# Local attention by blocks of 64 queries: four-head units on 64x64 tiles instead of two-head units with 192 keys

**Trace summary.** One profiled execution on the slowest core, in us unless ns is written; L12 is line 12 of the kernel. 1 busy time (PEld: TensorE's weight loads), 2 busy tenths in 40 slices (PEclk: granted clock), 3 DMA queues, 4 the chain that ended last, 5 costly groups with the idle time before them and its releaser, 6 DMA issues.

```text
span 841.4 us, 12993 instructions
## 1 busy us (share of the span) xinstructions
PE 673.9 (80%) x4514; PEld 406.8 (48%) x4514; DVE 588.3 (70%) x1285; ACT 520.9 (62%) x1237; POOL 237.2 (28%) x233
## 2 busy tenths in 40 slices
PE   6679976776889889858887887677898695779867
PEld 2322232542556556645554554254656543456545
DVE  7882348368998897577787764998454669874564
ACT  4479977654778777144776673745575475565742
POOL 5030040013889789512000000026231000452300
PEclk9689986888555555656999998969999797699998
DMA  9400000000000000000000000000000000000000
GB/s 296 142 1 1 2 2 0 1 0 1 1 2 1 1 2 1 1 0 1 1 2 1 2 2 0 1 0 1 2 2 1 0 1 1 0 2 1 1 1 25
DMA packets 9059, 10.54 MB, mean 13 GB/s; under 512 B 2746, under 2 KB 7844, under 8 KB 8868
## 3 DMA queue, kind: packets, MB, share of 16 engines
q1 hardware_dynamic: 8996, 9.73, 3.5%
HBM read 9.21 MB, written 0.52 MB: 12 GB/s over the span
## 4 chain that ended last, share of the span: by engine, by line
PE 45%; DVE 33%; ACT 9%; issue 8%; POOL 3%; DMA 0%; DVEq 0%; ACTq 0%; POOLq 0%
PE ps L1398 4%; PE ps L1561 4%; PE ps L1658 4%; DVE s_nmB L1040 3%; PE ps L1548 3%; PE ps L1641 3%; PE ps L1678 2%; DVE s_nmD L1319 2%; PE ps L1820 2%; PE ps L1803 2%; ACT arena L522 2%; PE ps L1839 2%; PE ps L1753 2%; PE ps L1469 2%; PE ps L1784 2%
## 5 line engine op out<-in xcount | busy, mean ns | idle before, releaser
L382 POOL TENSOR_SCALAR arena<-arena,s_rB,s_zpu 128x512 uint8<-128x512 f32 x128 | 115.9, 943 | 42.3 <-DVE s_rB L1013 41.5
L417 POOL TENSOR_TENSOR sq<-sq,s_rsD 128x384 f32<-128x384 f32 (+1 forms) x32 | 35.4, 1105 | 296.0 <-DVE s_rsD L1332 296.0
L560 ACT ACTIVATE arena<-ps,s_nmB 128x512 f32<-128x512 f32 x128 | 86.6, 683 | 31.4 <-DVE s_nmB L1040 30.8
L582 ACT ACTIVATE arena<-ps,s_nmx 128x512 f32<-128x512 f32 (+3 forms) x128 | 60.7, 527 | 49.7 <-DVE s_nmx L1138 49.3
L1040 DVE TENSOR_REDUCE s_nmB<-ps 128x2 f32<-128x1024 f32 x64 | 77.4, 1218 | 6.6 <-PE ps L1548 6.2
L1133 DVE TENSOR_REDUCE s_nmx<-ps 128x1 f32<-128x512 f32 (+3 forms) x128 | 56.6, 484 | 20.5 <-PE ps L1644 20.0
L522 ACT ACTIVATE arena<-ps 128x1024 f32<-128x1024 f32 x64 | 60.9, 1026 | 5.8 <-PE ps L1453 5.8
L1561 PE MATMUL ps<-cst,arena 128*128 128x128 f32 x256 | 61.9, 421 | 1.2 <-ACT arena L552 0.8
L1404 PE MATMUL ps<-ones 128*128 128x512 f16 x134 | 43.5, 488 | 22.2 <-ACT s_wn L493 6.6
L1319 DVE TENSOR_REDUCE s_nmD<-ps 128x2 f32<-128x384 f32 (+1 forms) x64 | 33.5, 524 | 39.1 <-PE ps L1787 28.9
L1561 PEld LDWEIGHTS ps<-cst,arena 128*128 128x128 f32 x256 | 49.3, 221 | 14.4 <-POOL arena L382 7.9
(11 more groups left out here) (344 smaller groups left out, 1562.3 us busy)
## 6 DMA issues: line engine op xcount, KB each, us to landing
vec<-in_vec SPq DMA_DIRECT2D x1, 1882.0 KB, 11.9
w_d<-in_wqkv SPq DMA_DIRECT2D x2, 768.0 KB
vec<-in_vec SPq DMA_DIRECT2D x1, 960.0 KB, 8.3
w_h<-in_w SPq DMA_DIRECT2D x2, 341.0 KB
x_tok<-in_x SPq DMA_DIRECT2D x1, 512.0 KB, 4.1
arena<-in_w_f SPq DMA_DIRECT2D x2, 256.0 KB, 7.9
rope<-in_rope SPq DMA_DIRECT2D x1, 512.0 KB, 10.4
w_do<-in_wo SPq DMA_DIRECT2D x2, 256.0 KB
```

The costliest lines, as they stand in the source:

```text
L382: nc.gpsimd.tensor_scalar(u8[:, n % 4, j // 2, :, 2 * (j % 2)], prob[:, n % 2, j * 512:j * 512 + 512], sm("rB", 8)[:, c:c + 1], sm("zpu", ...
L417: nc.gpsimd.tensor_tensor(pr, pr, per_row(rs, 256 - k0), ALU.mult).then_inc(sem["normD"], 1)
L560: nc.scalar.activation(prob[:, n % 2, j * 512:j * 512 + 512], ps[:, j, :], ACT.Exp, bias=sm("nmB", 8)[:, c:c + 1], accum_out=sm("sumB", 8) ...
L582: nc.scalar.activation(probC[:, n % 2, at(qt):at(qt) + w], ps[:, bank, col:col + w], ACT.Exp, bias=nmx[:, TB * b + qt, h:h + 1]).then_inc( ...
```

**Starting point.**

- time, median of 3 runs: 843.0 us (842.24 to 846.91)
- profiled execution, its own time: 843.34 us
- its span: 841.4 us
- mean granted TensorE clock: 0.813
- busy: TensorE / VectorE / ScalarE / GpSimd: 673.9 / 588.3 / 520.9 / 237.2 us
- shares of the chain that ended last: TensorE 45%, VectorE 33%, ScalarE 9%, issue 8%, GpSimd 3%

**Task.**

```python
def local_attention(q, k, v):
    b, h, n, d = q.shape            # 2, 8, 512, 64; called in each of two layers
    w = n // WINDOW                 # blocks of WINDOW = 64
    bq = q.reshape(b, h, w, WINDOW, d) * QK_SCALE
    bk = k.reshape(b, h, w, WINDOW, d)
    bv = v.reshape(b, h, w, WINDOW, d)
    bk, bv = (look_around(bk), look_around(bv))     # block before, then own block
    ...
    sim = jnp.einsum('bhwid,bhwjd->bhwij', bq, bk)
    mask = (i < j) | (i > j + WINDOW) | (j == -1)
    sim = jnp.where(mask, -jnp.finfo(sim.dtype).max, sim)
    attn = jax.nn.softmax(sim, axis=-1)
    out = jnp.einsum('bhwij,bhwjd->bhwid', attn, bv)
```

**Modification.** Units have one tile and four heads, so there are 8 per batch where there were 16. Each half tile (64 queries) gets its own 128 keys, the block before and its own: the odd block's in one product of 128 columns, the even block's in two products of 64 columns, the own block first, because its keys lie in two tiles. Queries are loaded as 64x64 weights, so row group (head) and column group (half) give four tiles. The mask is written first, by two products with the identity, 256 columns each. Probabilities are then 128 x 512 without unused columns, and four transposes replace eight per four heads (four of the first tile's). For even blocks the values' order is mixed: GpSimd copies values of this tile and of the one before into the place of the queries in `qkvD` (`mixed_values`), one tile per two units. Value products have 64 columns. The clearing of unused probability columns goes away. The steps of the rotary work, the output copies and the projections are placed anew in the shorter loop. The diff, cut to its core:

```diff
         def prob_d(U):
-            a = (wide["sq"], wide["dev"])[U // 2 % 2][:, 4 * (U % 2):4 * (U % 2) + 4, :]
-            return a.rearrange("p t c -> p (t c)").rearrange("p (j k) -> p j k", j=2)
+            return (wide["sq"], wide["dev"])[U // 2 % 2][:, 4 * (U % 2):4 * (U % 2) + 4, :]
+        def scores_d(u):
+            return ps[:, 6 * (u % 2):6 * (u % 2) + 2, 0:256].rearrange("p j (a k) -> p j a k", k=P)
...
+            def mixed_values(l, t):
+                b = t // TB
+                pool.wait_ge(sem["qkT_D"], 8 * (B * l + b) + 4)
+                if T * l + t:
+                    pool.wait_ge(sem["normD"], 2 * (T * l + t))
+                step(nc.gpsimd.tensor_copy(qkvD[0:WINDOW, t, 0:INNER], qkvD[0:WINDOW, t, 2 * INNER:3 * INNER]), "mixD")
+                if t % TB:
+                    step(nc.gpsimd.tensor_copy(qkvD[WINDOW:P, t, 0:INNER], qkvD[WINDOW:P, t - 1, 2 * INNER:3 * INNER]), "mixD")
             for l in range(DEPTH):
-                for u in range(T * 4):
-                    U = T * 4 * l + u
-                    k0 = P if u % (TB * 4) < 4 else WINDOW
-                    pool.wait_ge(sem["ratesD"], U + 1)
-                    pr = prob_d(U)[:, :, k0:256]
-                    rs = sm("rsD", 8)[:, 2 * (U % 4):2 * (U % 4) + 2]
-                    nc.gpsimd.tensor_tensor(pr, pr, per_row(rs, 256 - k0), ALU.mult).then_inc(sem["normD"], 1)
+                for b in range(B):
+                    for u in range(TB * 2):
+                        U = T * 2 * l + TB * 2 * b + u
+                        if u % 2 == 0:
+                            mixed_values(l, TB * b + u // 2)
+                        pool.wait_ge(sem["ratesD"], U + 1)
+                        rs = sm("rsD", 16)[:, 4 * (U % 4):4 * (U % 4) + 4]
+                        nc.gpsimd.tensor_tensor(prob_d(U), prob_d(U), per_row(rs, P), ALU.mult).then_inc(sem["normD"], 1)
...
-                            for j in range(2):
-                                c = 2 * (U % 4) + j
-                                h = 8 * (TB * b + t) + 2 * pair + j
-                                k0 = P if first else WINDOW
-                                nc.scalar.activation(prob_d(U)[:, j, k0:256], ps[:, 6 * (u % 2) + j, k0:256], ACT.Exp,
-                                                     scale=sm("dq8", 8 * T)[:, h:h + 1], bias=sm("nbD", 8)[:, c:c + 1],
-                                                     accum_out=sm("sumD", 8)[:, c:c + 1]).then_inc(sem["expD"], 1)
...
+                            for k in range(4):
+                                j, a = divmod(k, 2)
+                                c = 4 * (U % 4) + k
+                                h = 8 * (TB * b + u // 2) + 4 * (u % 2) + 2 * a + j
+                                nc.scalar.activation(prob_d(U)[:, k, :], scores_d(u)[:, j, a, :], ACT.Exp,
+                                                     scale=sm("dq8", 8 * T)[:, h:h + 1], bias=sm("nbD", 16)[:, c:c + 1],
+                                                     accum_out=sm("sumD", 16)[:, c:c + 1]).then_inc(sem["expD"], 1)
...
-                            pt, bank = probTD[:, v % 2, :], ps[:, 2 + v % 2, :]
-                            if v < 4:
-                                pt, bank = (a.rearrange("p (a b) -> p a b", a=2)[:, :, P:256] for a in (pt, bank))
-                            nc.scalar.activation(pt, bank, ACT.Copy).then_inc(sem["ptcD"], 1)
+                            nc.scalar.activation(probTD[:, v % 2, :], ps[:, 2 + v % 2, :], ACT.Copy).then_inc(sem["ptcD"], 1)
...
-                for a in (wide["sq"], wide["dev"]) if l == 0 else ():
-                    step(V.memset(a[:, :, :].rearrange("p t c -> p (t c)").rearrange("p (n k) -> p n k", k=256)[:, :, 0:WINDOW],
-                                  0.0), "outside")
...
-                            s2 = ps[:, 6 * (u % 2):6 * (u % 2) + 2, :]
-                            nm, nb = (sm(n, 8)[:, c:c + 2] for n in ("nmD", "nbD"))
-                            step(V.tensor_reduce(nm, s2[:, :, k0:256], X, ALU.max, negate=True))
-                            if b == 1 and u == 7:
...
+                            nm, nb = (sm(n, 16)[:, c:c + 4].rearrange("p (j a) -> p j a", j=2) for n in ("nmD", "nbD"))
+                            step(V.tensor_reduce(nm, scores_d(u), X, ALU.max, negate=True))
+                            if b == 1 and u == 5:
...
-                            free(V.tensor_tensor(nb, nm, dq8[:, hh:hh + 2], ALU.mult), "maxD")
...
+                            free(V.tensor_tensor(nb, nm, dq8[:, hh:hh + 4].rearrange("p (a j) -> p j a", j=2), ALU.mult),
+                                 "maxD")
...
+                            next(rest, None)
...
-                        if u >= 8 and u % 4 == 0:
-                            put_o(l, TB * b + u // 4 - 2)
-                        if b == 1 and u == 4:
+                        if u >= 5 and u % 2:
+                            put_o(l, TB * b + (u - 5) // 2)
+                        if b == 1 and u == 2:
...
-                        if b == 1 and u == 8:
+                        if b == 1 and u == 6:
...
-                        if b == 1 and u == 10:
+                        if b == 1 and u == 7:
...
+                    put_o(l, TB * b + TB - 2)
...
                     M(ps[:, 7, c + 64:c + 256], next_tile, f[:, t0:t0 + TB - 1, 64:D], start=False, stop=True)\
                         .then_inc(sem["shift_mm"], 1)
+                def s_d(b, u):
+                    t = TB * b + u // 2
+                    m = P * (u % (2 * TB) < 2)
+                    for j in range(2):
+                        M(ps[:, 6 * (u % 2) + j, 0:256], identb[:, :], dmask[:, m:m + P].unsqueeze(1).to_broadcast([P, 2, P]),
+                          start=True, stop=False)
+                    for a in range(2):
+                        for half in range(2):
+                            for j in range(2):
+                                r, pair = slice(64 * j, 64 * j + 64), 2 * (u % 2) + a
+                                q = qTD[r, pair, t * P + WINDOW * half:t * P + WINDOW * half + WINDOW]
+                                o = scores_d(u)[WINDOW * half:WINDOW * half + WINDOW, j, a, :]
+                                k = kTD[r, pair, t * P:t * P + P]
+                                if half == 0:
+                                    if t % TB:
+                                        M(o[:, WINDOW:P], q, kTD[r, pair, t * P - WINDOW:t * P], start=False, stop=False)
+                                    o, k = o[:, 0:WINDOW], k[:, 0:WINDOW]
+                                ins = M(o, q, k, start=False, stop=(a == 1))
+                    ins.then_inc(sem["sD"], 1)
+                def pv_d(t, v):
+                    for half in range(2):
+                        rows = slice(0, WINDOW if half == 0 and t % TB == 0 else P)
+                        for a in range(2):
+                            for j in range(2):
+                                pair, c = 2 * (v % 2) + a, P * (2 * j + a) + WINDOW * half
+                                values = 2 * INNER * half + DHD * (2 * pair + j)
+                                o = P * pair + WINDOW * half
+                                ins = M(ps[64 * j:64 * j + 64, 4 + t % 2, o:o + WINDOW], qkvD[rows, t, values:values + DHD],
+                                        probTD[rows, v % 2, c:c + WINDOW], start=True, stop=True)
+                    ins.then_inc(sem["pvD"], 1)
                 turn_qk(0)
                 for b in range(B):
                     pe.wait_ge(sem["qk_evA"], 4 * (B * l + b + 1))
                     pe.wait_ge(sem["qk_evV"], 4 * (B * l + b + 1))
-                    for u in range(TB * 4 + 3):
-                        U = T * 4 * l + TB * 4 * b + u
-                        if u == TB * 4 and b == 0:
-                            pe.wait_ge(sem["expD"], 2 * U)
+                    for u in range(TB * 2 + 3):
+                        U = T * 2 * l + TB * 2 * b + u
+                        if u == TB * 2 and b == 0:
+                            pe.wait_ge(sem["expD"], 4 * U)
                             turn_qk(1)
-                        if u < TB * 4:
-                            t, pair = divmod(u, 4)
-                            t += TB * b
-                            k0 = P if t % TB == 0 else WINDOW
+                        if u < TB * 2:
                             if u >= 2:
-                                pe.wait_ge(sem["expD"], 2 * (U - 1))
-                            if b == 1 and u == 7:
+                                pe.wait_ge(sem["expD"], 4 * (U - 1))
+                            if b == 1 and u == 5:
                                 shift_rows(0)
-                            for j in range(2):
-                                M(ps[:, 6 * (u % 2) + j, k0:256], qTD[64 * j:64 * j + 64, pair, t * P:(t + 1) * P],
-                                  kTD[64 * j:64 * j + 64, pair, (t - 1) * P + k0:(t + 1) * P], start=True, stop=False)
```

(106 more changed lines are left out.)

**Effect.** New time over old: 0.9636, so faster.

The changed kernel takes 813.39 us (median of 4 runs, 807.23 to 816.33) against 843.31 us for the kernel before, run beside it. The ratio is 0.9636, with a 95% interval of 0.9578 to 0.9694: 30 us faster. The profiled execution took 814.73 us, its span is 812.9 us, and the mean granted TensorE clock fell from 0.813 to 0.784.

What follows compares the result with a forecast made beforehand. GpSimd was taken to bound local attention's first batch and TensorE its second. Gains of 4 us in each batch, 8 us per layer, made 16 us over two layers: 827 us predicted, range 812 to 838.

Steps and rivals of the forecast that it cites:

- GpSimd binds the first batch, at 4.2 us per unit.: Local attention, first batch: GpSimd's 512-element normalisation, about 2.2 us, plus value copies of 1 to 2 us set 4.2 us per unit.
- Eight units of 4.2 us and 3 us of filling against 41 us: 4 us gained.: Local attention, first batch of each layer: 34 us for eight units plus 3 us filling replace 41 us, gaining 4 us.
- Second batch: 3.1 us per unit, 25 us instead of 31, 2 us of deeper filling: 4 us gained.: Local attention, second batch: TensorE needs 3.1 us per unit against 4.0 for two old units; 4 us gained after filling.
- Small products take between half and all of the present cost.: TensorE in local attention: 46 smaller records replace 36 per four heads, each at half to all of its present cost.
- More gaps lower the granted clock: Local attention, both batches: held at 4.7 us per unit with a lower clock, 3 us more per layer, 849 us; slower 0.08.

**Why the prediction was right, and why it was too small.**

The forecast was 827 us, within 812 to 838, and faster; measured were 813.4 us. The direction held, and the gain was 30 us where 16 had been worked out.

**The main cause is the size of the unit, not the smaller products.** A unit is the set of heads of one tile that passes through the engines together. With units of two heads again, and the tiles, the 128 keys, the halved transposes and GpSimd's copies kept, the kernel took 845.2 us, 1.0028 times the kernel before; with four heads it takes 0.9636 times. So on the new tiles the larger unit is worth the whole gain. Larger units with the old products were not built, so whether they would bring as much there isn't known.

Halving the number of units halves what every unit costs regardless of its size, such as VectorE's bias product and reciprocal (0.16 to 0.18 us each for two heads or four), and leaves fewer hand-overs (136 pieces of the chain in the second batch before, 106 and 100 after in the two layers). About half of the gain comes by VectorE's instructions. With only VectorE's maxima, bias products and reciprocals split back into pieces of two heads the kernel took 828.0 us, 14.6 us more than the changed kernel and so 46% of the 31.8 us between two-head and four-head units (828.0 less 813.4, over 845.2 less 813.4). The rest was not taken apart further.

**How much of it is the clock.** With two-head units the granted clock was 0.57 in the first batch, against 0.68 with four heads, so the comparison had to be made at equal clocks too. With the same added mask products in both, to work against a falling clock, the kernels took 847.6 against 814.8 us, and in the second batch, where both then ran at 1.00, two-head units took 44.07 us and four-head units 39.28 us. In the first batch, at 0.57 and 0.58, two-head units took 40.4 us, and four-head units 35.9 us even with their score products in a slower order. So at equal clocks 4.8 and 4.4 us per layer, some 18 of the 32 us (an estimate from these two differences, for two layers), are the price of the number of units. What part of the rest comes through the lower clock wasn't separated.

**What the fewer columns bring** is small at two heads. In the second batch at full clock the two-head kernel with added masks took 44.07 us in spite of those masks (45.5 us at 0.96 in the other layer), against 46.4 us before, so there the new products bring some 1 to 2 us; TensorE's pauses before loads of another kind alone fell from some 6 to 2.2 us. In the first batch no two-head run on the new tiles had a clock above 0.76; how it would do at full clock stays open.

Point by point:

- *"GpSimd binds the first batch, at 4.2 us per unit."* Wrong engine: VectorE binds it, busy 28.3 of 33.3 us. Splitting its maxima, bias products and reciprocals in two added 3.8 us to its time there and 0.4 us to GpSimd's, and the batch grew by 3.3 us. Cutting VectorE's rotary work there to an eighth took away 13.6 us of its time, and with it 6.1 us of GpSimd's, and shortened the batch by 10.4 us, from 33.25 to 22.88 us, and the kernel to 794.9 us. Cutting GpSimd's copies to 8 of 512 columns shortened it by 0.7 us, though that removed only 1.9 us of GpSimd's time. GpSimd isn't quite off the path: of the chain that ended last in this batch 18.3 us lie on VectorE and 6.1 us on GpSimd. The rows that the prediction names already had GpSimd busy for only 15.10 of 29 us and VectorE for 24.51. The number was close by luck: units came 4.48 us apart. GpSimd's slow instructions (1.93 us for 512 elements beside the rotary work, 1.04 us alone) are a consequence of VectorE's work, not the limit. The Trainium skill, SBUF — State Buffer, section "SBUF: two separate sides", says that a GpSimd instruction that reads SBUF and a VectorE instruction with two SBUF inputs take turns at one pair of ports, whole instructions at a time; the trace agrees, with 1.93 against 1.04 us, and 1.62 against 0.60 us for a copy.
- *"Eight units of 4.2 us and 3 us of filling against 41 us: 4 us gained."* This is the term that was mis-sized. The 41 us ran from the first to the sixteenth normalisation, fifteen intervals; against it belong seven intervals, not eight. (The 2.6 us between units that the prediction reads there are 41.07 us over sixteen; over fifteen they are 2.74.) Measured: seven intervals of 4.48 us, 31.3 us, so 9.7 us less; filling, the time before the first normalisation, 3.6 us more, and 1.4 us less at the end: 7.5 us gained (7.8 in the second layer).
- *"Second batch: 3.1 us per unit, 25 us instead of 31, 2 us of deeper filling: 4 us gained."* The pace was right (3.12 us in the first layer, 2.74 in the second), the filling too (1.7 us), the count wrong in the same way: seven intervals of 3.12 us are 21.8 us against 30.6 us, 8.8 us less, and 6.8 us gained with the filling (8.5 in the second layer).
- *"Small products take between half and all of the present cost."* Twelve score products of four heads, 24 records, end 0.74 us after the first starts, thanks to tiles that work at the same time: sorted so that neighbours use the same tile they take 1.23 us, and the kernel 819.1 us. The Trainium skill, TensorEngine Tiling (Array Packing), section "Key Properties", states that different tiles can run loads and products in parallel and that a change of the tiling mode drains the engine; the first half of this is what the two orders show, and for the second half the trace has pauses of 0.17 to 0.41 us at the first load of another shape, without showing what ends them.
- *"More gaps lower the granted clock"*, the way in which it could have been slower. The clock did fall, from 0.87 and 0.83 to 0.68 and 0.69 in the first batch, where it doesn't show: with added mask products the batch took 33.26 us at 0.85, without them 33.25 us at 0.68. Behind it, the transposes between the batches took 1.3 to 1.5 us longer, and the second batch 39.6 and 37.9 us at 0.91 and 0.96, where the kernel with the rotary work cut had 37.0 us at 1.00 (and 39.5 us at 0.91 in its other layer). With those it gives back some 2.5 to 4 us per layer (1.3 and 2.6 us, 1.5 and 0.9 us). That gaps are what lowered it isn't shown: with two-head units TensorE had fewer of them by its records, busy 32.5 of 40.4 us, and a lower clock still, 0.57.

**What to carry to other kernels.**

In a pipeline of small steps over several engines, count first what each round costs whatever its size (short vector instructions, hand-overs): on the new tiles doubling the unit was worth 32 us of 845, while the smaller products alone brought the kernel nothing (1.0028 times the time before). To compare paces, count intervals on both sides, from first to last, and take filling and ends from the trace separately. An engine whose instructions get slow may be waiting for the one that binds; take its work away before calling it the limit, and look in the trace how much work really went: copies cut to 8 of 512 columns took only 1.9 us from GpSimd in the batch in question.

**What the runs showed of the hardware.**

The granted clock fell to 0.50 for long stretches while TensorE was busy by its records: with two-head units on 64x64 tiles the first batch had 32.5 of 40.4 us busy at a mean clock of 0.57, the kernel before, with larger products, 30.5 of 40.7 us at 0.87. Each transpose done three times raised it to 0.71 and 0.76 in that batch and to 1.00 in the second, without making the kernel faster. I hadn't expected busy records and a low clock together. A busy share at a low clock can't be set beside one at full clock, though, because the same records last longer: the transposes between the batches took 3.71 us at 1.00, 5.05 us at 0.72 and 6.41 us at 0.57 (with two-head units, second layer). What lowers the clock on small tiles stays open.
